# Edge stage of a four-layer graph network: indices copied eight quads ahead, and GpSimd waiting for VectorE's addition itself

## What was changed

IDX has eight places instead of four. ScalarE copies the indices of quad n+8 behind addition n, and those of quads 4 to 7 at the start. The gather of quad n waits for its indices and for addition n-4 by itself. G has four places, as before. The copy keeps its position ahead of the relu.

```diff
--- before.py
+++ after.py
@@ -91,6 +91,7 @@
        "new_turned": 22, "support": 24}
 POSITIONS = QN + LAG["support"] + 4
 EWN = 6
+IDX_QUADS = 2 * QUADS
 
 
 def group_schedule():
@@ -209,7 +210,7 @@
         REL_WT = sb("REL_WT", [P, 2 * TROWS])
         REL = REL_WT[:, 0:TROWS]
         WT = REL_WT[:, TROWS:2 * TROWS]
-        IDX = sb("IDX", [P, QUADS, QUAD], I32)
+        IDX = sb("IDX", [P, IDX_QUADS, QUAD], I32)
 
 
         T1f = T1[:, :, :].rearrange("p b f -> p (b f)")
@@ -881,7 +882,13 @@
 
             def edge_gathers():
                 for n in range(QN):
-                    quad_gathers(n // QUADS, n % QUADS)
+                    q = n % QUADS
+                    wait_alone(pool, staged, n + 1)
+                    if n >= QUADS:
+                        wait_alone(pool, rows_added, n - QUADS + 1)
+                    for u in range(QUAD):
+                        pool.indirect_dma_start(G[:, q * QUAD + u, :], None, tables[1],
+                                                bass.IndirectOffsetOnAxis(ap=IDX[:, n % IDX_QUADS, u:u + 1], axis=0)).then_inc(gathered[q], 16)
                 wait_alone(pool, staged, QN)
 
             pool.memset(ACC[:, :, :], 0.0).then_inc(acc_ready, 1)
@@ -1077,8 +1084,8 @@
             def dense_quad(n):
                 i, q = n // QUADS, n % QUADS
                 act.wait_ge(rows_added, n + 1)
-                if n < QN - QUADS:
-                    stage((n + QUADS) * QUAD, q)
+                if n < QN - IDX_QUADS:
+                    stage((n + IDX_QUADS) * QUAD, n % IDX_QUADS)
                 hidden = HE[:, q * QUAD:(q + 1) * QUAD, 0:F]
                 act.activation(hidden, hidden, ACT.Relu).then_inc(relu_done, 1)
                 if n + 1 < QN:
@@ -1229,6 +1236,8 @@
                     slot(t, 2, second_part)
 
             def edge_way():
+                for n in range(QUADS, IDX_QUADS):
+                    stage(n * QUAD, n)
                 for n in range(POSITIONS):
                     if n < QN:
                         dense_quad(n)
```

## The program it belongs to

```python
def _L1_gnn_ref(x, edge_attr, mW1, mb1, mW2, mb2, uW1, ub1, uW2, ub2, gamma, beta, edge_index):
    src, dst = (edge_index[0], edge_index[1])
    msg_in = jnp.concatenate([x[src], x[dst], edge_attr], axis=-1)
    msgs = jnp.maximum(msg_in @ mW1 + mb1, 0.0) @ mW2 + mb2
    agg = jax.ops.segment_sum(msgs, dst, num_segments=num_nodes)
    cnt = jax.ops.segment_sum(jnp.ones((dst.shape[0],), x.dtype), dst, num_segments=num_nodes)
    agg = agg / jnp.clip(cnt, 1.0)[:, None]
    upd_in = jnp.concatenate([x, agg], axis=-1)
    upd = jnp.maximum(upd_in @ uW1 + ub1, 0.0) @ uW2 + ub2
    ...

h = jnp.maximum(_layernorm(x, axis=-1), 0.0)
x = x + _L0_gnn_ref(h, edge_weight, src, dst)
h = jnp.maximum(_layernorm(x, axis=-1), 0.0)
x = x + _L1_gnn_ref(h, edge_attr_2, ...)
h = jnp.maximum(_layernorm(x, axis=-1), 0.0)
x = x + _L2_gnn_ref(h, src, dst, edge_weight, ...)
h = jnp.maximum(_layernorm(x, axis=-1), 0.0)
x = x + _L3_gnn_ref(h, edge_attr_128, batch0, edge_index, ...)
```

## The kernel as it stood

| what | value |
|---|---|
| median of 3 runs | 5701.65 us (5671.66 to 5704.06) |
| the profiled execution's own time, its span | 5664.87 us, 5662.6 us |
| PE busy | 4795.8 us (85%) |
| VectorE (DVE) busy | 3441.5 us (61%) |
| GpSimd (POOL) busy | 2060.2 us (36%) |
| ScalarE (ACT) busy | 1870.1 us (33%) |
| granted TensorE clock | 0.926 |
| the gathers of the edge stage, L879 | x1664, first start 1417.2 us, last 4215.3 us |
| VectorE's addition, L1984 | x416, 285.2 us, 414.6 us idle before it until a remote event |

### Profiler output for the unedited kernel

How to read it: one execution, slowest core, us unless ns; L and a number is a source line. 1 busy time by engine, 2 the same in 40 slices (tenths; PEclk the granted TensorE clock), 3 DMA queues, 4 the chain that set the end, 5 groups by cost and what they waited for, 6 DMA issues and landing times.

```text
span 5662.6 us, 115981 instructions
## 1 busy us (share of the span) xinstructions
PE 4795.8 (85%) x36490; PEld 3982.4 (70%) x36490; DVE 3441.5 (61%) x9487; ACT 1870.1 (33%) x4197; POOL 2060.2 (36%) x2575
## 2 busy tenths in 40 slices
PE   0599999999676888888878888888888999999998
PEld 0499999998455677677767676777776666666665
DVE  4799999996455555555555555555554444444444
ACT  0565566655111111111111111111113444445445
POOL 5411111111665555555555555555540111111000
PEclk9799999999787888998889988899989999999999
DMA  4344444445344555555555555555556554554554
GB/s 103 144 204 204 204 207 207 207 207 205 102 107 117 153 156 160 154 160 163 157 155 160 158 161 155 160 159 157 166 146 207 187 184 179 183 191 171 192 182 159
DMA packets 555658, 953.08 MB, mean 168 GB/s; under 512 B 116611, under 2 KB 417779, under 8 KB 523971
## 3 DMA queue, kind: packets, MB, share of 16 engines
q1 hardware_dynamic: 278867, 703.16, 34.7%
q0 software_dynamic: 58304, 121.69, 8.8%
q10 hardware_dynamic: 218160, 124.35, 8.0%
HBM read 695.13 MB, written 253.77 MB: 168 GB/s over the span
## 4 chain that ended last, share of the span: by engine, by line
PE 65%; DVE 13%; issue 10%; another core or an unknown queue 7%; DVEq 2%; ACT 1%; ACTq 1%; DMA 1%; POOL 0%; SPq 0%; POOLq 0%
PE ps L1637 20%; PE ps L1434 12%; PE ps L1337 8%; PE ps L1554 7%; PE ps L1423 6%; PE ps L1321 4%; PE ps L1323 3%; DVE ACC L2133 2%; DVE BIG L1984 2%; DVE T L1904 1%; DVE BIG L1904 1%; PE ps L1424 1%; DVE BIG L1977 1%; DVE ACC L2131 1%
## 5 line engine op out<-in xcount | busy, mean ns | idle before, releaser
L879 POOL DMA_INDIRECT BIG<-table,IDX x1664 | 1612.0, 969 | 1216.8 <-ACT IDX L1056 739.4
L1434 PE MATMUL ps<-BIG 128*128 128x257 f32 x3328 | 1061.7, 444 | 397.1 <-issue 136.1
L1434 PEld LDWEIGHTS ps<-BIG 128*128 128x128 f32 x3328 | 634.0, 216 | 586.5 <-issue 188.3
L1423 PE MATMUL ps<-T,BIG 128*128 x3328 | 682.2, 328 | 54.2 <-issue 30.7
L1337 PE MATMUL ps<-H,ACC 128*128 128x128 f32 x4802 | 689.9, 284 | 0.0
L1423 PEld LDWEIGHTS ps<-T,BIG 128*128 128x128 f32 x3328 | 586.5, 218 | 114.1 <-issue 78.3
L1337 PEld LDWEIGHTS ps<-H,ACC 128*128 128x128 f32 x4802 | 588.0, 191 | 0.2 <-ACT ACC L1028 0.2
L1984 DVE TENSOR_TENSOR BIG<-ps,BIG 128x512 f32<-128x512 f32 x416 | 285.2, 686 | 465.2 <-remote 414.6
L2133 DVE TENSOR_TENSOR ACC<-ACC,ps 128x257 f32 x1146 | 478.1, 417 | 144.3 <-remote 52.0
L1028 ACT ACTIVATE BIG<-ps 128x392 bf16<-128x392 f32 x784 | 390.2, 498 | 468.5 <-PE ps L1323 468.5
L1056 ACT ACTIVATE IDX<-SRC 128x4 int32<-128x4 uint16 x416 | 84.9, 205 | 1342.3 <-DVE BIG L1984 1091.1
(11 more groups left out here) (278 smaller groups left out, 8686.1 us busy)
## 6 DMA issues: line engine op xcount, KB each, us to landing
weight_mat<-ACC SPq DMA_DIRECT2D x49, 3136.0 KB, 9.2
REL_WT<-count_mat SPq DMA_DIRECT2D x73, 1568.0 KB, 6.5
BIG<-count_mat SPq DMA_DIRECT2D x72, 1568.0 KB, 6.6
count_mat<-BIG SPq DMA_DIRECT2D x49, 1568.0 KB, 12.8
REL_WT<-weight_mat SPq DMA_DIRECT2D x270, 256.0 KB
BIG<-in_edge_attr SPq DMA_DIRECT2D x834, 64.0 KB
BIG<-rel_tab ACTq DMA_DIRECT2D x416, 128.0 KB
BIG<-in_edge_attr ACTq DMA_DIRECT2D x830, 64.0 KB
```

The source lines that it names most:

```text
L879: pool.indirect_dma_start(G[:, q * QUAD + u, :], None, tables[1], bass.IndirectOffsetOnAxis(ap=IDX[:, q, u:u + 1], axis=0)).then_inc(gathe ...
L1423: pe.matmul(to, DT[:, q % 2, u * P:(u + 1) * P], T1[:, b[q * QUAD + u], :], start=True, stop=False)
L1434: return pe.matmul(PS[4 + u][:, 0:2 * F + 1], D[k * QUAD + u], HE[:, k * QUAD + u, :], start=True, stop=True)
```

## Expected

It took neither PE, the busiest engine, nor GpSimd alone as the limit, but both joined by the ring of four G slots. Of 36 us from earlier gathers it kept 20, leaving about 5682; forecast 5680 us, 5640 to 5715.

## Measured

Change in run time: +0.43%.

The changed kernel takes 5706.16 us (median of 32 runs, 5685.57 to 5723.61), the kernel before 5680.09 us (32 runs, 5657.97 to 5704.06). The ratio is 1.0043, 95% interval 1.0032 to 1.0053: a small loss whose interval leaves out 1. The profiled execution took 5710.43 us.

The account below looks back on a forecast made before the run.

Parts of the forecast that it names:

- The addition waits for a late gather: Edge stage: VectorE's addition waited remotely 101 times, 271.1 us between 2000 and 4000 us, read as late gathers.
- The start moves 0.25 us: Ring of G slots: gather hanging on addition n-4 itself starts 0.25 us earlier, skipping the index copy and short gap.
- An earlier gather pays where the addition waits: Edge stage: about 142 waits in 416 quads, times 0.25 us, is 36 us; 20 us taken as gain.
- Slower if earlier gathers met the attribute and weight loads: Edge stage: sums wait longer, 0.13 us net lost per quad, about 5755 us; slower by over 1% given 0.07.

## Looking back

### Why the prediction was wrong

**The main cause.** The gathers never were late: they had landed 18.3 us before their addition on the mean, so an earlier start had nothing to give. What the addition waited for was PE. While GpSimd issues a long unbroken run of indirect DMAs, most of PE's semaphore signals are held and reach VectorE only about 1.6 us after the run ends. With the gathers replaced by plain loads of fixed rows, the same bytes, the kernel took 4722.0 us in place of 5782.73, and PE's signal came 0.01 us behind its matmul on the mean; in the kernel before it came 3.31 us behind. The earlier start itself is what cost the 26 us. With the changed kernel at 1.0052 of before, the one that differs from it only in that the gathers wait for ScalarE's copy again came to 0.9998 on the same chip, and the one whose gathers wait for the relu to 0.9997. Why it costs is not shown.

**"The addition waits for a late gather": the step that failed.** It took the rows that name a remote event (271.1 us in 101 waits between 2000 and 4000 us) for late gathers, since the gather is the only transfer that the addition waits for. The landings in the trace show the gather of a quad in SBUF 18.3 us before its addition on the mean. The event was PE's own signal, recorded so late that the profile could not tie it to the matmul that sent it. The timeline that I read held the warning: GpSimd stood idle until the addition at 2532.04 was done, so it had already issued the gathers of the three quads behind that one, about 5 us each, and the gather of the addition's own quad was some 15 us old.

**The start moves 0.25 us.** Right: the median went from 1.02 to 0.78 us behind the addition, and the copy and the relu kept their place.

**"An earlier gather pays where the addition waits": 36 us, of which 20 kept.** Wrong in sign, 26 us lost between the medians of 32 runs. That the time still came out inside the stated 5640 to 5715 us is luck in part: the sum started from 5701.65 us, the median of three runs, which lies 21.56 us above the median of 32. Where the time went can be counted, and that is a count, not a cause. What 0.24 us should bring over some 200 pauses is 48 us. Against it stand, in the traces of before and after, some 16 more pauses (211 and 212, not 193 and 198) of 3.5 us each, 56 us, and an addition that comes 0.14 us later behind each run (2.02 against 1.88 us, means of the two traces), 30 us. In sum the pauses went from 695 and 711 us to 732 and 746. That is 36 us on the mean, near the 43 us by which the stage of the first two traces differs. How far to trust such a count: with the start put back and with the start behind the relu the pauses add up to 808 and 774 us, and the kernel took 5774.7 and 5778.76 us.

**Why an earlier start costs pauses is open.** In the changed kernel VectorE more often stands at a sum and not at the addition when PE's signals come through (92 and 84 pauses, 49 and 50 before), and then has that sum and what stands behind it to do before the addition that releases GpSimd. That fits a run that closes the way 0.24 us sooner, before the last sums are through: signals that end in the first us of a run came through promptly in 67%, in the third in 27%. But one kernel speaks against this as the whole: with eight places of IDX and the start put back VectorE went on with a sum in 99 pauses and with the addition in 66, much as in the changed kernel (115 and 58 on that chip), and it took the time of the kernel before. The link from the start to the time is shown by the runs; the way between them is not, and no run moved a single signal.

**"Slower if earlier gathers met the attribute and weight loads".** The side was right, and the landings speak against the reason. The attribute rows landed 4.8 us (median) before their first sum after the change, 1.6 us at the 5th percentile, and the weights of a group 4.2 us or more before their product, as far as their landings are recorded. The runs do not settle it: ScalarE issues its attribute loads some 0.89 us behind the addition, so only the changed kernel, with 0.78 us, starts its gathers ahead of them; the two others, with 1.02 and 1.55 us, start behind them and took the same time. No run tried the early start with that order kept.

**Deeper IDX.** It costs nothing: the kernel that keeps it and puts the start back ran at 0.9998 of before.

### What to carry to other kernels

A "remote" or unknown releaser is no proof of a late transfer: compare each load's landing with its consumer's start before giving it a price, and look at what the engine that goes on did in the meantime. Here the landing was 18.3 us early. Where GpSimd issues indirect DMAs in long runs, look at how PE's signals arrive beside them. Breaking such runs up, or having fewer of them, may be worth far more than starting them earlier; here only kernels that leave out half or all of the gathers were tried. A ring whose consumer finds its data many microseconds early gains nothing from an earlier start, and where the engines' pauses are timed by something else, as here, it can lose: 26 us of 5680.

### What the runs showed of the hardware that was not expected

PE's signals whose matmul ends 3 to 11 us into an unbroken run of indirect DMAs by GpSimd were recorded promptly in 5% of cases, and in 99% with GpSimd paused for over 1.5 us. With four gathers in a quad (runs mostly of eight, some 10 us) the kernel took 5690 us, with two (runs of 2.2 us) 4734 us on the same chip; with none it took 4722 us on a chip where four took 5783 us. VectorE's signals were not held: ScalarE's relu started 0.15 us behind its addition at the 90th percentile in the traces of before and after, and also where the addition ended over 3 us into a run of gathers. What in the chip holds PE's signals is open: the writing of the descriptors, their transfers in flight or their completion were not told apart, nor scattered rows from consecutive ones by themselves. Nor is it known whether the signal or the matmul's own completion is late, since the trace's matmul ends are modelled.

The Trainium skill, page "DMA: Bandwidth & Descriptors", section "SWDGE vs HWDGE vs iDMA", advises to issue plain transfers from SyncE or ScalarE and irregular ones from GpSimd. No run here issued a plain transfer from GpSimd, so none compares the two engines for it; the one that put plain loads from ScalarE in place of the gathers took 4722.0 us.

PE's granted clock followed: 0.88 in the edge stage with the holds, 0.99 without, and the same matmuls of the stage were 2225.57 us busy against 1813.23. The kernel before took 5680 to 5690 us on some chips and 5781 to 5783 on others, so only ratios within one chip were compared.
